# The place in the instruction stream at which VectorE's two attention loops begin

**Profile.** One profiled execution on the slowest core, in us unless ns is written; L12 is line 12 of the kernel. 1 busy time (PEld: TensorE's weight loads), 2 busy tenths in 40 slices (PEclk: granted clock), 3 DMA queues, 4 the chain that ended last, 5 costly groups with the idle time before them and its releaser, 6 DMA issues.

```text
span 12342.0 us, 230258 instructions
## 1 busy us (share of the span) xinstructions
PE 6580.8 (53%) x49836; PEld 5530.1 (45%) x50514; DVE 5973.3 (48%) x25649; ACT 4861.0 (39%) x11885; POOL 6183.8 (50%) x7563
## 2 busy tenths in 40 slices
PE   3445555544599998544444445454444444444444
PEld 2444444444488886333333333333333333333333
DVE  6445522222277776655655556565433333333334
ACT  4222222222255554444444444444444444444444
POOL 0555555555577774444444444444444454444444
PEclk9777777777799998666666666666555555555555
DMA  3222222222233332111111111112111111111113
GB/s 123 42 42 42 43 43 43 43 43 43 52 85 86 86 86 60 34 35 34 35 35 34 35 35 35 35 35 34 23 18 19 18 19 18 19 18 19 19 18 22
DMA packets 992174, 495.83 MB, mean 40 GB/s; under 512 B 831266, under 2 KB 842580, under 8 KB 991252
## 3 DMA queue, kind: packets, MB, share of 16 engines
q0 software_dynamic: 168832, 302.29, 11.1%
q1 hardware_dynamic: 702868, 169.41, 7.3%
q10 hardware_dynamic: 119840, 18.68, 0.9%
HBM read 356.46 MB, written 151.48 MB: 41 GB/s over the span
## 4 chain that ended last, share of the span: by engine, by line
another core or an unknown queue 31%; issue 24%; DVE 16%; PE 13%; SPq 9%; DVEq 4%; ACTq 1%; ACT 1%; DMA 1%; POOL 0%; POOLq 0%
SPq L488 5%; PE ps_all L1019 3%; PE ps_all L1029 3%; DVE arena L1595 3%; SPq L490 2%; PE ps_all L1042 2%; PE ps_all L1039 2%; DVE shift L1620 1%; DVEq L400 1%; DVE arena L1682 1%; ACTq L787 1%; SPq L414 1%; DVE arena L1627 1%; DVE arena L1624 1%
## 5 line engine op out<-in xcount | busy, mean ns | idle before, releaser
L714 POOL DMA_INDIRECT arena<-table,arena x3616 | 3513.1, 972 | 3995.9 <-DVE arena L1682 2805.8
L664 POOL DMA_INDIRECT z_s<-arena x1660 | 1596.1, 961 | 1582.9 <-ACT arena L769 795.5
L1138 PE MATMUL ps_all<-arena 128*128 128x8 bf16 (+1 forms) x10848 | 432.2, 168 | 3544.0 <-DVE arena L1673 3239.3
L1138 PEld LDWEIGHTS ps_all<-arena 128*128 128x128 bf16 x10848 | 370.1, 105 | 3716.9 <-DVE arena L1673 2914.6
L1150 PE MATMUL ps_all<-arena 128*128 128x132 f32 (+1 forms) x7232 | 1687.7, 407 | 1.8 <-DVE acc L1699 1.8
L1150 PEld LDWEIGHTS ps_all<-arena 128*128 128x128 f32 x7232 | 1501.4, 306 | 2.6 <-issue 2.6
L1662 DVE TENSOR_TENSOR arena<-arena,ps_all 128x16 f32<-128x16 f32 (+1 forms) x904 | 146.3, 162 | 2513.6 <-remote 2480.5
L887 ACT ACTIVATE arena<-arena 128x16 f32<-128x16 f32 (+1 forms) x904 | 191.4, 212 | 2846.0 <-DVE arena L1673 2806.3
L989 PE MATMUL ps_all<-w_edge,arena 128*128 128x128 f32 x3320 | 669.7, 367 | 1014.9 <-ACT arena L769 1014.5
L873 ACT ACTIVATE arena<-lanes_b,arena 128x128 bf16<-128x128 bf16 x3616 | 1150.2, 388 | 134.5 <-DVE arena L1563 104.0
L1595 DVE TENSOR_REDUCE arena<-ps_all 128x2 f32<-128x1024 f32 x904 | 1099.5, 1216 | 197.1 <-issue 156.8
(11 more groups left out here) (268 smaller groups left out, 15466.4 us busy)
## 6 DMA issues: line engine op xcount, KB each, us to landing
arena<-z_s SPq DMA_DIRECT2D x452, 264.0 KB, 2.7
arena<-table,arena POOLq DMA_INDIRECT x3616
arena<-rec_d SPq DMA_DIRECT2D x1660, 10.0 KB
z_s<-arena POOLq DMA_INDIRECT x1660
rec_d<-in_rec ACTq DMA_DIRECT2D x1, 16160.0 KB, 57.1
arena<-ids_d SPq DMA_DIRECT2D x904, 4.0 KB
arena<-pos_d ACTq DMA_DIRECT2D x830, 0.5 KB
arena<-pos_d SPq DMA_DIRECT2D x830, 0.5 KB
```

The costliest lines, as they stand in the source:

```text
L664: pool.indirect_dma_start(z_s, bass.IndirectOffsetOnAxis(ap=slot[:, g.slot(SLOTS), u:u + 1], axis=0), z_out[:, g.slot(SLOTS), u, :], None) ...
L714: pool.indirect_dma_start(g_rows[:, r, u * step + CODE_WORDS:(u + 1) * step], None, tables[n], bass.IndirectOffsetOnAxis(ap=ids[:, r, 0, u ...
L1138: mm = pe.matmul(ps[5][:, u * 2 * heads:(u + 1) * 2 * heads], turned[:, g.slot(SLOTS), 0, u * P:(u + 1) * P], lk[:, part, :], start=(part ...
```

**Starting point.**

| what | value |
|---|---|
| time before, median of 3 runs | 12351.51 us (12342.82 to 12352.08) |
| the profiled execution's own time | 12343.59 us |
| its span | 12342.0 us |
| VectorE (DVE) busy | 5973.3 us, 48% |
| GpSimd (POOL) busy | 6183.8 us, 50% |
| TensorE (PE) busy | 6580.8 us, 53% |
| ScalarE (ACT) busy | 4861.0 us, 39% |
| stretch of attention layer 1, about | 5000 to 8650 us |
| stretch of attention layer 2, about | 8650 to 12342 us |
| DMA queue q14, "instruction" | 604 packets, 4.95 MB |

**Computes.**

```python
def _gat_layer(x, src, dst, W, a_src, a_dst, b, heads, ch, concat):
    n = x.shape[0]
    h = (x @ W).reshape(n, heads, ch)
    alpha_src = jnp.sum(h * a_src, axis=-1)
    alpha_dst = jnp.sum(h * a_dst, axis=-1)
    e = alpha_src[src] + alpha_dst[dst]
    e = jnp.where(e > 0, e, NEG_SLOPE * e)
    alpha = _segment_softmax(e, dst, n)
    msg = h[src] * alpha[:, :, None]
    out = jax.ops.segment_sum(msg, dst, num_segments=n)
    out = out.reshape(n, heads * ch) if concat else out.mean(axis=1)
    return out + b
```

**Modification.**

```diff
-LOOP_AT = (68, 0)
...
-def pipelined(eng, items, depth, step, before=0, peel=PEEL, unroll=UNROLL, each_round=None, cuts=(), round_in_step=False):
+def pipelined(eng, items, depth, step, before=0, peel=PEEL, unroll=UNROLL, each_round=None, cuts=(), round_in_step=False, loop=None):
...
-            with eng.Fori(0, last - first) as turn:
+            with (loop or eng.Fori)(0, last - first) as turn:
...
+DVE = mybir.EngineType.DVE
+LOOP_SLOT = 8
...
+    def turns_of_dve(first, last):
+        return nc.Fori(first, last, engines=(DVE,), head_slot={DVE: LOOP_SLOT})
...
-                for _ in range(LOOP_AT[n]):
-                    dve.sem_inc(S("go"), 1)
...
-                attention_pipeline(dve, 8, attend, n, buckets.load, round_in_step=True)
+                attention_pipeline(dve, 8, attend, n, buckets.load, round_in_step=True, loop=turns_of_dve)
```

More of the change, by code:

```diff
@@ L158, in part_cols, with attention_pipeline @@
     return slice(PART_AT[k], PART_AT[k] + PARTS[k])
-def attention_pipeline(eng, depth, step, layer, each_round=None, round_in_step=False):
-    pipelined(eng, GROUPS, depth, step, layer * GROUPS, peel=2 * SLOTS, unroll=SLOTS, each_round=each_round, round_in_step=round_in_step)
+def attention_pipeline(eng, depth, step, layer, each_round=None, round_in_step=False, loop=None):
+    pipelined(eng, GROUPS, depth, step, layer * GROUPS, peel=2 * SLOTS, unroll=SLOTS, each_round=each_round,
+              round_in_step=round_in_step, loop=loop)
+DVE = mybir.EngineType.DVE
+LOOP_SLOT = 8
 class Chain:
```

**After the run.** Run time went down by 2.5%.

The changed kernel took 12041.49 us (median of 8 runs, 12027.87 to 12044.71), the kernel before 12344.9 us beside it (8 runs): ratio 0.9752, 95% interval [0.9741, 0.9762], about 303 us faster. The prediction of 12,345 us was wrong; the rival that it named on the fast side (12,050 us) is what happened. The profiled execution after took 12045.48 us, with a span of 12043.8 us against 12342.0 us.

The account below looks back on a forecast made before the run. Bound by waits between VectorE and GpSimd: the 318.4 us of gaps stay, increments save under 5 us, branches over padding cost about 2.7 us per layer; zero within 5 us, so 12,345 us, range 12,055 to 12,400 us.

Parts of the forecast that it names:

- the rival that it named on the fast side: Loop body begun near a block's start touches one block less, stays loaded; both gaps vanish, about 12,050 us; faster: chance 0.36.
- the ring: VectorE and GpSimd wait on each other: gathers start when VectorE's product frees a slot; GpSimd waits 2,781.7 us in both layers.
- the head is fetched anew wherever it lies: At both attention loops' starts, the first block is still fetched at every branch back, so the 318.4 us stay.
- the 318.4 us of both gaps: VectorE's idle time at the two loops' heads, 152.4 us and 166.0 us, 54 times in each layer.
- no change: Likeliest case for the whole kernel: the sum is zero within 5 us; chance 0.48 for within 0.2%.
- The branch over the padding: A branch over padding gives back about one gap of 2.7 us in each layer.
- under 5 us: Estimated saving from removing 68 increments ahead of the first loop, at 0.07 to 0.11 us between neighbouring instructions.

**Why the prediction was wrong.**

- **The cause.** The 303 us come from VectorE's instruction fetch. Before, each of the 108 turns of its two attention loops ended with a branch back to code that was no longer loaded: 2.70 us of idle time before the first maximum in the turn shown, 152.4 us over the turns of layer 1 and 151.5 us over those of layer 2. With the heads at slot 8 (place 8 of a fetch block) the idle time is 0.21 us in a turn, 14.6 and 18.0 us in all, and the instruction packets fall from 604 to 77. Layer 1 ends 139.8 us earlier and layer 2 takes 158.7 us less, which together are the 298 us of the span. Where the code lies is enough: with 30 more semaphore increments ahead of it, and no slot asked for, the kernel before took 12025.1 us instead of 12331.97 us.
- **What decides it is how many pieces of 128 instructions the loop touches.** Packets of 8.2 KB (4.95 MB / 604) arrive as VectorE passes about the 20th, 148th and 276th instruction of a turn before the change. The two loops have 340 and 335 instructions and were tried from other slots. Loops that end at slots 371 and 372 (heads at 36 and 32) showed no gap; loops that end at 391 and 392 (heads at 56 and 52) paid 171.7 and 169.0 us. The boundary of the third piece, 384, lies between. Two runs put one layer's loop on either side of it, and only the layer beyond lost its gain: they took 12218.15 us (layer 2 beyond) and 12206.65 us (layer 1 beyond), against 12035.02 us with both loops at slot 8 and the increments kept, on the same chip.
- **Right: the ring.** The prediction said that time lost ahead of VectorE's product is time of the kernel, since GpSimd starts its gathers on it. In layer 1, 137.8 us less idle time (152.4 - 14.6) ended the layer 139.8 us earlier. Not all of that need be the gap, as the first maximum also came 24.0 us sooner (4934.0 to 4910.0 us); but with the increments put back, which brought the late entry back, the layer from its first to its last maximum was still 133.8 us shorter (3751.4 to 3617.6 us). In layer 2, 133.5 us less idle time (151.5 - 18.0) went with 158.7 us; where the other 25 us come from was not traced.
- **Wrong: that the head is fetched anew wherever it lies.** The prediction kept the 318.4 us of both gaps in its sum and took "no change" as the likeliest case, because two loops "at unrelated places" paid the same gap, so that the place seemed not to matter. The places were not unrelated: by the instructions in the trace the loops begin 1,291 apart (340 of the first loop and 951 behind it), which is ten pieces of 128 and 11 instructions, so both heads lay near the end of a piece (about 20 and 10 instructions before it) and both loops touched four pieces. Two samples from one place were taken for two places. The count of five packets a turn was at hand; that they come 128 instructions apart, and that 340 instructions from slot 8 end 36 slots short of the fourth piece, could have been read from the same trace. The prediction also put two of the five packets inside the gap; the second came at 8044.5 us, after the gap's end at 8044.12 us, and the reading of a fetch rests on the first.
- **Right in mechanism: the rival, its price in part by luck.** It said that a body begun near the start of a block touches one block less and stays loaded, and priced that at 300 us from 318.4 us in the rows; 303 us were measured. But the 318.4 us hold the 14.5 us of a wait at layer 2's entry that is no gap of a turn, and the idle time that went is 271 us (303.9 to 32.6 us). The branch over the padding cost what was forecast, 2.6 and 2.7 us once in each layer.
- **The increments were harmless in themselves.** The prediction gave them under 5 us, although 68 times its 0.07 to 0.11 us are 4.8 to 7.5 us; VectorE idles 8.76 us where they stand and 1.31 us without them. Put back with the heads kept at slot 8 the kernel took 12035.02 us, ratio 0.9756 [0.9740, 0.9772] against 0.9752 [0.9741, 0.9762] without them. They delayed the first maximum of layer 1 from 4910.0 to 4930.5 us, and the layer's last maximum only from 8545.6 to 8548.1 us. Their harm lay in where they put the code: with 98 of them instead of 68, and no slot asked for, the kernel took 12025.1 us, ratio 0.9752 [0.9736, 0.9769], as fast as the change.
- **The TensorE clock.** In layer 2 the granted clock was 0.50 (the lower level, 1.2 GHz) in both kernels, and that layer still gained 158.7 us:

```profile
8650.00:12342.00 3692.00, 1602.92 (x13256) 1427.42 (x13482) 1448.13 (x9558) 1651.13 (x4595) 1753.21 (x1816) 0.50 0.14 19
```

```profile
8497.00:12043.00 3546.00, 1601.08 (x13310) 1430.49 (x13539) 1464.25 (x9587) 1655.31 (x4609) 1748.72 (x1821) 0.50 0.15 19
```

  These are the stretches of layer 2 before and after (length, busy us and instructions of TensorE's matmuls and loads, VectorE, ScalarE and GpSimd, then the clock): about the same work in 146 us less, at the same clock. In layer 1 the clock did change, from 0.67 to 0.71, between the two levels:

```profile
5000.00:8650.00 3650.00, 1796.50 (x13739) 1283.67 (x13958) 2172.13 (x9380) 1620.12 (x4363) 1706.15 (x1744) 0.67 0.18 35
```

```profile
5000.00:8497.00 3497.00, 1705.14 (x13681) 1228.63 (x13898) 2142.12 (x9347) 1613.31 (x4346) 1720.67 (x1739) 0.71 0.18 36
```

  In all six kernels it went with the gap: 0.67 and 0.68 in the two that had the gap in layer 1, 0.71 in the four that did not. So the clock was not seen to change apart from the gap, but how much of layer 1's 139.8 us came through it was not separated.
- **Left open.** The boundary is known only to lie between slots 372 and 391 at the loop's end. As the two loops are almost equally long, the times alone would also fit a boundary for the head, between slots 36 and 52; the packets speak for the end. Why four pieces are too many is a reading and was not tested: in a turn that touches four, five packets come, which fits one for the missed head and one, for the next piece, at the entry into each of the four. After the change no packet of this queue comes from 5073 to 8506 us; the next one, at 8506.7 us, follows about 49 instructions after layer 1's last turn, when VectorE has just passed into the fourth piece, which begins 36 instructions behind the loop. So that piece seems to have been loaded all along: four pieces would be held, and a loop that touches four would bring in a fifth. A loop in one layer at a bad slot cost 172 and 183 us, together more than the 297 us that both old places cost there (12331.97 - 12035.02). In layer 1 the gap from slot 52 is longer (3.2 us a turn against 2.8 us) and 55 us stand at the entries into later pieces; why the gap's length depends on the slot is not known.

**What to carry to other kernels.**

Where the idle time at a loop's head ends on nothing that the profile shows (152.4 us here), or on other work (the view puts layer 2's 166.0 us down to a matmul, yet they went with the loop's place), and the instruction queue has packets in every turn, count the loop's instructions on that engine and find its head's place from the times of the packets. If the loop would touch fewer pieces from another place, move the head; here 340 instructions from slots 8 and 32 stayed loaded and from slot 52 did not. Two loops that pay the same are evidence against the place only once their places are known to differ.

**What the runs showed of the hardware that was not expected.**

Instructions come to VectorE in packets of 8.2 KB, 128 instructions apart. The Trainium skill, "Runtime: NRT & Kernel Launch", section "Instruction fetch mechanics", tells of refills in blocks of 16 KiB or 256 instructions, two of which are held, and of a fetch when a taken branch leaves that window. The fetch on the branch back agrees with the 2.70 us gap and the packet in it. The refills in blocks do not agree with VectorE's packets, which come singly, 8.2 KB each and 128 instructions apart. If a slot is counted from the start of such a block, which no run shows, the loops from slots 32 and 52 also lie within the same two blocks (they end at 372 and 392), and only the second paid (13.8 against 169.0 us). The measurement decides.

Beside the gap at the head, a loop that is fetched anew each turn idles at entries into later pieces: 23.9, 15.8 and 15.5 us over the turns of layer 1 at slot 52.

A late entry into a layer need not cost time: 20.5 us of delay of the first maximum were down to 2.5 us at the layer's end, in one trace of each kernel.
